# Queries in three block ranges, ScalarE scaling of the second normalisation, a padded 16-row product, a first slab in two transfers, and a new order

### What does this kernel compute?

```python
x = L0_attn_x_q                                   # 1 x 2048 x 128
x = x + 0.5 * ffn(layernorm(x), W_r, W_k, W_v, mu_r, mu_k)
x = x + attn(layernorm(x), w_q, w_k, w_v, w_o)    # 16 heads of 64, causal
x = x + 0.5 * ffn(layernorm(x), W_r, W_k, W_v, mu_r, mu_k)

def ffn(x, W_r, W_k, W_v, mu_r, mu_k):            # x_prev: x one row earlier, zeros first
    xr = mu_r * x + (1 - mu_r) * x_prev
    xk = mu_k * x + (1 - mu_k) * x_prev
    return sigmoid(xr @ W_r.T) * (square(relu(xk @ W_k.T)) @ W_v.T)
```

### What was edited?

Queries are projected for blocks 0 to 3, 4 to 7 and 8 to 15, in 3, 3 and 6 steps. The second normalisation of jobs 1 to 3 is scaled on ScalarE by activations, with a product on VectorE for the bias; the first normalisation of job 1 goes from ScalarE to VectorE. Blocks 0 to 3 of the input come in two transfers of two blocks, and the order of the loads is another. The product of the 16-row tile reads 128 columns of a padded tile instead of 16, and the rows past 16 are not read. The order of steps is new on every engine; the number of warm steps and products is the same (7 and 44).

```diff
-ACT_SCALED = [1, 2, 3]
+ACT_SCALED = {"a": [2, 3], "b": [1, 2, 3]}
...
-Q_BLOCKS = [(0, 8), (8, 16)]
+Q_BLOCKS = [(0, 4), (4, 8), (8, 16)]
 Q_HEADS = [range(0, 3), range(3, 6), range(6, 8), range(8, 11), range(11, 14), range(14, 16)]
-Q_USES = [(b0, b1, heads) for b0, b1 in Q_BLOCKS for heads in Q_HEADS]
+Q_USES = [(b0, b1, heads) for b0, b1 in Q_BLOCKS
+          for heads in (Q_HEADS if b1 - b0 > 4 else (range(0, 6), range(6, 11), range(11, 16)))]
 FOLDS = 2
...
 PROGRAMS = {
     "pe": """
-        warm warm warm warm T1 warm R K warm T1 V R K G T1 V warm T1 T2 R K G T2 V Q R Q Q Q Q Q T2 piece
-        piece K piece piece piece V piece row M piece piece scores M piece piece scores row piece piece T2
-        piece piece scores scores piece Q Q av piece piece scores Q scores piece av piece Q row av av piece
-        piece Q scores Q scores piece piece av scores av piece scores scores av row scores piece av piece av
...
+        warm warm T1 warm K R T1 V R K T1 warm T1 warm V G R K T2 warm G Q V T2 Q Q Q piece piece R piece
+        piece warm piece piece Q piece Q row piece T2 piece K piece scores row scores piece piece V piece
+        piece scores M scores piece av av piece scores piece scores row T2 piece av av piece piece scores Q
+        piece av Q av piece scores scores piece Q Q scores piece av Q scores row Q scores av av piece av
+        piece scores piece av piece av piece scores piece av piece scores piece scores piece scores piece M
...
     "act": """
-        wmix xT tanh scale relu xT scale tanh relu xT scale G xT T2 tanh relu G T2 Q tanh Q Q Q Q Q values
-        values T2 relu row M M row exp values T2 exp Q exp Q exp z Q row Q exp Q Q exp exp exp z exp exp row
...
+        wmix xT relu xT scale.a tanh tanh scale.a xT relu xT G tanh relu T2 G scale.b Q T2 Q Q tanh Q Q
+        scale.b Q row values T2 relu row exp exp exp M values exp scale.b z row T2 values exp values exp exp
+        Q Q z exp Q exp Q exp Q row Q exp exp exp z exp exp exp exp exp row exp M exp exp z exp exp exp exp
...
     "dve": """
-        stats.a scale.a stats.a shift stats.a stats.a shift update masks valid stats.b shift update scale.b
-        mix stats.b low scale.b mix low update Q stats.b Q Q Q scale.b Q Q piece piece piece low piece piece
-        neg update piece stats.b piece edge piece piece neg piece scale.b piece piece edge piece low masks
...
+        stats.a scale.a stats.a stats.a scale.a shift.a valid stats.a shift.a update stats.b mix update
+        scale.b stats.b masks mix shift.b low update Q Q low Q piece piece stats.b piece piece neg Q shift.b
+        piece piece piece Q Q piece neg piece piece low edge piece piece edge update piece stats.b low_p
...
-    ("act", "scale"): ACT_SCALED, ("dve", "shift"): ACT_SCALED,
-    ("dve", "scale.a"): [job for job in range(JOBS) if job not in ACT_SCALED],
+    ("act", "scale.a"): ACT_SCALED["a"], ("dve", "shift.a"): ACT_SCALED["a"],
+    ("act", "scale.b"): ACT_SCALED["b"], ("dve", "shift.b"): ACT_SCALED["b"],
+    ("dve", "scale.a"): [job for job in range(JOBS) if job not in ACT_SCALED["a"]],
+    ("dve", "scale.b"): [job for job in KEY_JOBS if job not in ACT_SCALED["b"]],
...
-        ze = sb("ze", [C, H, NB])
+        ze = sb("ze", [C, H + TB // NB - 1, NB])
...
-            slab(0)
+            for half in range(2):
+                sp.dma_start(xk[:, 2 * half:2 * half + 2, :], x_slab[:, 2 * half:2 * half + 2, :])\
+                    .then_inc(d_half[half], 16)
             sp.dma_start(mus[:, :], mu).then_inc(d_mu, 16)
             sp.dma_start(wf[:, :, :], w_ffn).then_inc(d_wf, 16)
+            for job in KEY_JOBS[1:]:
+                slab(job)
             sp.dma_start(tab[:, :], table).then_inc(d_tab, 16)
-            slab(1)
             sp.dma_start(wqk[:, :, :, :], w_qk).then_inc(d_qk, 16)
-            for job in KEY_JOBS[2:]:
-                slab(job)
             sp.dma_start(wvo[:, :, :, :], w_vo).then_inc(d_vo, 16)
...
-                        left = ze[:, h, :] if t == 2 else zo[:, t, h, :]
+                        left = ze[:, h:h + TB // NB, :].rearrange("c h r -> c (h r)") if t == 2 else zo[:, t, h, :]
                         mm = pe.matmul(bank[0:left.shape[1], i * MW:(i + 1) * MW], left, fo[:, h, :],
...
                 if step == "scale":
-                    act.wait_ge(s_nmr, ACT_SCALED.index(n) + 1)
-                    wait(act, s_t1, n - 1)
-                    for i, (src, to) in enumerate(tiles_of("a", n)):
-                        mm = act.activation(to, src, ACT.Identity, bias=nmr[:, n, i:i + 1], scale=rs[:, 0, n, i:i + 1])
-                    mm.then_inc(s_xna, 1)
+                    kind = rest[0]
+                    k = "ab".index(kind)
+                    act.wait_ge(s_nmr[kind], ACT_SCALED[kind].index(n) + 1)
+                    if kind == "a":
+                        wait(act, s_t1, n - 1)
+                    for i, (src, to) in enumerate(tiles_of(kind, n)):
+                        mm = act.activation(to, src, ACT.Identity, bias=nmr[:, k, n, i:i + 1],
+                                            scale=rs[:, k, n, i:i + 1])
+                    mm.then_inc(s_xna[kind], 1)
...
-                    elif n in KEY_JOBS:
+                    elif n in KEY_JOBS[1:]:
                         dve.wait_ge(d_x[n], 16)
-                    else:
+                    elif n in END_JOBS:
                         dve.wait_ge(s_acc, SUMS * (2 if n == END_JOBS[0] else 3))
                     tiles = tiles_of(kind, n)
                     for i in range(len(tiles)):
+                        if kind == "a" and n == 0 and i % 2 == 0:
+                            dve.wait_ge(d_half[i // 2], 16)
                         src = stat_input(kind, n, i)
                         mm = dve.bn_stats(bn[0:src.shape[0], k, n, i, :], src)
                     mm.then_inc(s_bn[kind], 1)
...
                 elif step == "shift":
 
-                    dve.wait_ge(s_rs["a"], n + 1)
-                    dve.scalar_tensor_tensor(nmr[:, n, :], mv[:, 0, n, :, 0], -1.0, rs[:, 0, n, :], ALU.mult, ALU.mult)\
-                        .then_inc(s_nmr, 1)
+                    kind = rest[0]
+                    k = "ab".index(kind)
+                    dve.wait_ge(s_rs[kind], n + 1)
+                    dve.scalar_tensor_tensor(nmr[:, k, n, :], mv[:, k, n, :, 0], -1.0, rs[:, k, n, :], ALU.mult,
+                                             ALU.mult).then_inc(s_nmr[kind], 1)
...
             pool.memset(fo[0:1, :, C:MW], 1.0).then_inc(s_set, 1)
+            pool.memset(ze[:, H:, :], 0.0).then_inc(s_set, 1)
```

More of the change, by code:

```diff
@@ L141 @@
     "pe": """
-        warm warm warm warm T1 warm R K warm T1 V R K G T1 V warm T1 T2 R K G T2 V Q R Q Q Q Q Q T2 piece
-        piece K piece piece piece V piece row M piece piece scores M piece piece scores row piece piece T2
-        piece piece scores scores piece Q Q av piece piece scores Q scores piece av piece Q row av av piece
-        piece Q scores Q scores piece piece av scores av piece scores scores av row scores piece av piece av
-        av piece scores piece av piece scores av piece scores piece piece scores av piece piece scores
@@ L147 @@
[L147 to L156, removed]
@@ L157 @@
-        scores av oproj scores scores av scores av scores av scores av av scores av scores scores oproj av
-        scores av av scores scores av scores av scores av oproj av av av av oproj oproj oproj T1 oproj K V R
-        T1 K R V
+        warm warm T1 warm K R T1 V R K T1 warm T1 warm V G R K T2 warm G Q V T2 Q Q Q piece piece R piece
+        piece warm piece piece Q piece Q row piece T2 piece K piece scores row scores piece piece V piece
+        piece scores M scores piece av av piece scores piece scores row T2 piece av av piece piece scores Q
@@ new lines @@
+        piece av Q av piece scores scores piece Q Q scores piece av Q scores row Q scores av av piece av
+        piece scores piece av piece av piece scores piece av piece scores piece scores piece scores piece M
+        piece piece av scores piece scores piece av row av scores piece av piece av piece scores piece av av
+        piece piece scores oproj oproj scores piece oproj piece av oproj scores piece scores piece oproj
+        piece scores scores oproj av scores piece av row scores av piece av scores piece av piece av scores
@@ new lines @@
+        av piece av piece av scores piece scores piece scores piece scores piece scores piece av piece
+        scores piece av piece scores piece av av piece row av scores scores av piece scores av av piece
+        scores piece av scores scores piece av piece av av scores piece piece scores scores piece piece av
+        scores piece scores piece av piece av piece scores scores av av scores av av row scores scores av
+        scores av scores piece scores av scores av av av scores av av av scores piece scores oproj oproj
@@ L160 @@
+        scores piece oproj scores oproj scores oproj piece oproj av piece piece av av piece piece scores
```

(65 more changed lines are left out.)

### What does the profiler show before the change?

The page is one execution under the profiler, slowest core; times in us unless marked ns, Lnnn a source line. Parts: engine busy times, 40 slices in busy tenths (PEclk is TensorE's granted clock), DMA queues, the critical chain, the costliest instruction groups (busy, mean ns, idle before and its releaser), DMA issues.

```text
span 198.4 us, 3917 instructions; the slowest of 8 cores (196.5 to 198.4 us)
## 1 busy us (share of the span) xinstructions
PE 185.3 (93%) x1039; PEld 147.8 (75%) x1041; DVE 153.7 (77%) x482; ACT 121.6 (61%) x297; POOL 81.4 (41%) x138
## 2 busy tenths in 40 slices
PE   7999887879899999999999999999999999999944
PEld 2467555846588888888888888899997678799933
DVE  0666297989999998999979986889857884667841
ACT  2247576583666976667475846585667647677321
POOL 6295332253321442526342633343444237468210
PEclk9999999999999999999999999999999999999975
DMA  4970000000000000000000000000000000000000
GB/s 96 271 304 3 5 0 0 2 5 0 0 14 6 0 0 3 0 10 8 3 0 0 0 0 4 2 0 2 3 0 0 3 2 0 0 5 0 3 0 26
DMA packets 2208, 3.88 MB, mean 20 GB/s; under 512 B 734, under 2 KB 1420, under 8 KB 1932
## 3 DMA queue, kind: packets, MB, share of 16 engines
q1 hardware_dynamic: 2188, 3.63, 5.9%
HBM read 3.35 MB, written 0.13 MB: 18 GB/s over the span
## 4 chain that ended last, share of the span: by engine, by line
PE 85%; DVE 7%; issue 3%; ACT 3%; POOL 0%; POOLq 0%; DVEq 0%; ACTq 0%
PE ps L565 9%; PE ps L600 9%; PE ps L589 9%; PE ps L601 9%; PE ps L604 8%; PE ps L591 8%; PE ps L590 8%; PE ps L618 5%; PE ps L479 5%; PE ps L553 3%; PE ps L512 3%; PE ps L507 2%; PE ps L519 2%; PE ps L543 2%; DVE xv L785 1%
## 5 line engine op out<-in xcount | busy, mean ns | idle before, releaser
L992 POOL TENSOR_TENSOR p_parts<-prob,p_parts 128x192 fp32r<-128x192 f32 (+8 forms) x88 | 52.9, 603 | 76.6 <-ACT p_parts L725 76.4
L724 ACT ACTIVATE prob<-ps 128x512 f32<-128x512 f32 (+8 forms) x88 | 46.4, 527 | 35.2 <-PE ps L591 10.2
L857 DVE TENSOR_REDUCE most<-ps 128x1 f32<-128x512 f32 (+3 forms) x86 | 51.6, 612 | 5.2 <-PE ps L565 3.7
L725 ACT ACTIVATE p_parts<-ps 128x512 fp32r<-128x512 f32 (+8 forms) x88 | 46.3, 526 | 0.0
L883 DVE TENSOR_TENSOR p_parts<-prob,p_parts 128x320 fp32r<-128x320 f32 (+8 forms) x88 | 38.1, 447 | 6.4 <-ACT p_parts L725 6.4
L600 PE MATMUL ps<-p_parts,vh 128*128 128x512 f32 (+8 forms) x88 | 32.2, 366 | 0.0
L589 PE MATMUL ps<-qh,xh 128*128 128x512 f32 (+8 forms) x88 | 32.2, 365 | 0.0
L601 PE MATMUL ps<-p_parts,vl 128*128 128x512 f32 (+8 forms) x88 | 31.3, 356 | 0.0
L591 PE MATMUL ps<-ql,xh 128*128 128x512 f32 (+8 forms) x88 | 31.2, 354 | 0.0
L590 PE MATMUL ps<-qh,xl 128*128 128x512 f32 (+8 forms) x88 | 31.2, 354 | 0.0
L604 PE MATMUL ps<-p_parts,vh 128*128 128x512 f32 (+8 forms) x88 | 31.1, 353 | 0.0
(11 more groups left out here) (117 smaller groups left out, 261.6 us busy)
## 6 DMA issues: line engine op xcount, KB each, us to landing
xk<-x_slab SPq DMA_DIRECT2D x4, 256.0 KB, 6.7
wqk<-w_qk SPq DMA_DIRECT2D x1, 1024.0 KB, 8.0
wvo<-w_vo SPq DMA_DIRECT2D x1, 1024.0 KB, 11.0
xo<-xk SPq DMA_DIRECT2D x16, 8.0 KB
wf<-w_ffn SPq DMA_DIRECT2D x1, 192.0 KB, 4.4
y<-xo SPq DMA_DIRECT2D x2, 64.0 KB, 1.6
qh<-mrow SPq DMA_DIRECT2D x7, 2.0 KB
xe<-xk SPq DMA_DIRECT2D x4, 2.0 KB
```

The source lines that it names most:

```text
L724: act.activation(prob[:, n % NE, off:end], bank, ACT.Exp, scale=SCALE)
L725: act.activation(ph[:, n % NP, off:end], bank, ACT.Exp, scale=SCALE).then_inc(s_ex, 1)
L857: dve.tensor_reduce(most[:, m % 2, tile, part:part + 1], ps[:, mx_bank((step, n)), 0:keys], AX.X, ALU.max).then_inc(s_rd, 1)
L992: pool.tensor_tensor(pl[tile], prob[whole], ph[tile].bitcast(F32), ALU.subtract).then_inc(s_pp, 1)
```

### How long did it take before?

| what | value |
|---|---|
| median of 3 runs | 200.16 us (199.54 to 200.37) |
| profiled execution | 200.17 us, span of its slowest core 198.4 us |
| spans of the cores | 196.5 to 198.4 us, clock 0.982 to 0.993 |
| TensorE busy | 185.3 us, 93% of the span |
| VectorE busy | 153.7 us, 77% |
| ScalarE busy | 121.6 us, 61% |
| GpSimd busy | 81.4 us, 41% |
| TensorE busy from 60 to 185 us | 125.00 us, VectorE 104.39 us |
| chain that ended last | TensorE 85%, VectorE 7%, ScalarE 3% |

### What happened to the run time?

The edit saved 1.1% of the run time.

The changed kernel takes 198.27 us (198.14 to 198.61, 4 runs) against 200.26 us (199.54 to 201.76, 4 runs): a ratio of 0.9893, with a 95% interval of 0.9859 to 0.9927. That is 2.1 us less (1.5 to 2.8), where 3.4 us were forecast; 198.27 us lies in the range, on its slow side. In some executions of these kernels two to four cores run at a lower clock and the time is some 16 us longer; all comparisons here are among the undisturbed ones.

A forecast was written before the change was run, and what follows sets the result against it. The prediction took TensorE to bound the kernel, with no idle time from 60 to 185 us. Its terms summed as -1.0 - 2.7 - 1.7 + 2.0 = -3.4 us, so 196.8 us, with a range of 193.8 to 199.3.

The forecast's parts named there:

- What bounds the kernel: TensorE, with no idle time from 60 to 185 us; filling its earlier gaps or shortening its work comes off the end.
- First term: At the start: fewer warm-up products ahead of the first transpose and the slab in halves, about 1.0 us gained.
- Second term: 20 to 60 us: first pieces and scores no longer wait for the second job, one scaling goes to ScalarE; 2.7 us gained.
- Third term: Padded product of the 16-row tile: about 0.29 us less in each of six uses, 1.7 us in all.
- Fourth term: Queries of blocks 0 to 7: 32 products of 68 columns instead of 16 of 136, a cost of 2 us.
- The other side: Short query products cost the full 4 us, VectorE waits return the earlier work: 201.5 us; slower by over 0.5%, chance 0.06.

### Why was the prediction right in direction and range, and its gain too large by over a microsecond?

The kernel got 2.1 us faster (ratio 0.9893, 0.9859 to 0.9927). The main cause is the order that the narrower query blocks allow: the products of the first pieces start at 36.1 us instead of 41.7, among the query products of blocks 4 to 7, and TensorE is idle for 3.75 us before 60 us instead of 6.62. With the queries of blocks 0 to 7 all put ahead of the pieces again, and all else left changed, the kernel took 1.001 (0.9954 to 1.0067) of the time before, and the first scores came 2.7 us later, 2.0 of them by this edit, as the second T2 was 0.7 us late in that execution. The idle time from 20 to 60 us was 4.04 us then, for 2.84 in the changed kernel and 6.01 in the kernel before; which part of the new order took away the other 2.0 us was not tried by itself. The padded product adds the other part of the gain, and the dearer query products take most of it back on TensorE.

**What bounds the kernel, TensorE from 60 us on: right.** It is busy for 125.00 us before and 124.99 us after of the 125 us from 60 to 185 us. The last weighted sum starts 2.2 us earlier, and this is what less idle time and less work of TensorE add up to (the sum is below).

**First term, 1.0 us from an earlier first transpose: the step that failed.** The transpose did come earlier, by 1.0 us on the mean of the cores, as forecast. The first T2, the transpose whose output serves as keys, came 0.8 us earlier, but the second T2 only 0.1 us. What failed is that each microsecond at the first transpose is one at the end.

One reason is the input. In both orders VectorE's update of the first job stands behind the statistics of the third and the fourth, and those need their slabs. In the changed kernel, core 4 has its first transpose 1.45 us later than core 2 and its first T2 0.55 us earlier. Core 2, then core 4 (timeline rows):

```profile
7.59 0.63 PE L492 MATMUL ps<-ident,xn 128*128 128x128 f32 x4
...
10.77 0.87 DVE L781 BATCH_NORM_STATS2 bn<-xk 128x6 f32<-128x128 f32 x4 [2.12 <-DMA xk<-x_slab]
...
13.65 0.86 DVE L781 BATCH_NORM_STATS2 bn<-xk 128x6 f32<-128x128 f32 x4
...
16.34 1.90 POOL L980 TENSOR_TENSOR wqd<-wqk 128x1024 f32<-128x1024 f32 x1
16.40 1.85 DVE L804 SCALAR_TENSOR_TENSOR nmr<-mv,rs 128x4 f32<-128x4 f32 x1 [1.47 <-POOL rs L961]
...
18.18 0.68 DVE L828 SCALAR_TENSOR_TENSOR gated<-gate,ps 128x512 f32<-128x512 f32 x1
18.20 1.90 POOL L980 TENSOR_TENSOR wkd<-wqk 128x1024 f32<-128x1024 f32 x1
...
18.89 1.75 DVE L831 SCALAR_TENSOR_TENSOR xk<-gated,xk 128x512 f32<-128x512 f32 x1
...
26.50 0.63 PE L532 MATMUL ps<-ident,xv 128*128 128x128 f32 x4 [0.56 <-issue]
```

```profile
9.04 0.63 PE L492 MATMUL ps<-ident,xn 128*128 128x128 f32 x4 [1.54 <-DVE xn L796]
...
13.03 0.86 DVE L781 BATCH_NORM_STATS2 bn<-xk 128x6 f32<-128x128 f32 x4
...
18.26 1.75 DVE L831 SCALAR_TENSOR_TENSOR xk<-gated,xk 128x512 f32<-128x512 f32 x1
...
25.95 0.60 PE L532 MATMUL ps<-ident,xv 128*128 128x128 f32 x4
```

On all eight cores the update ends 7.0 us behind the start of the fourth job's statistics, whatever the first transpose did. On five of them TensorE has slack: it idles for 0.56 us right ahead of the first T2, and the chain of waits goes through the landing of the second or third slab and not through the first transpose. Core 2:

```profile
3.06 7.68 DMA xk<-x_slab
...
10.77 0.88 DVE bn L781 x4
```

The other three (0, 4 and 6) have no slack: there the second half of the first slab lands late, the first transpose starts at 8.8 to 9.1 us, and TensorE works from it to the first T2 with 0.2 us idle at most. Even so their first T2 is the earliest of the eight, 25.7 to 26.0 us. Core 4:

```profile
1.19 4.18 DMA xk<-x_slab
...
9.04 0.63 PE ps L492 x4
```

So a core whose first transpose is early hands the wait on to its next slab. In the kernel before, the chain goes through the first transpose on six of eight cores, the slowest among them: it was on the path that the prediction read, and the next slab close behind it was not looked at. With the first slab back in one transfer the first transpose was 0.3 us later and the first T2 0.6 us earlier, as the fourth job's statistics began 0.5 us earlier; that is one execution, without an interval. A run with a longer warm-up, meant to move the transpose by 1.2 us, moved it by 0.35 us and settled nothing.

The other reason lies between the first and the second T2, which are 5.8 us apart on the mean of the cores for 5.1 before. GpSimd's step on the variance takes 1.62 us beside VectorE's mixing products where it took 0.23, and the scaling ahead of the second T2 takes 1.64 us on ScalarE where VectorE takes 1.11. Rows of core 2 of the changed kernel, then of core 2 with this scaling back on VectorE:

```profile
27.68 1.62 POOL L957 TENSOR_SCALAR ve<-mv 128x4 f32<-128x4 f32 x1 [1.36 <-DVE mv L786]
...
27.81 1.40 DVE L817 SCALAR_TENSOR_TENSOR xm<-xd,mus,xkT 128x512 f32<-128x512 f32 x2
...
30.66 1.64 ACT L640 ACTIVATE xv<-xk,nmr,rs 128x127 f32<-128x127 f32 x4 [0.67 <-DVE nmr L804]
```

```profile
30.47 1.11 DVE L796 TENSOR_SCALAR xv<-xk,mv,rs 128x127 f32<-128x127 f32 x4 [1.26 <-POOL rs L961]
```

With the scaling back on VectorE the second T2 starts at 31.23 us instead of 32.00, and the first T2 where it did (26.14, 26.21). So the part that moved work off VectorE took most of the early start away again. It gave as much back later: with the scaling on VectorE the stretch from the first scores to the last weighted sum took 0.8 us longer.

A further hold sits ahead of the first T2. In the new order the first job's update runs beside GpSimd's subtractions over 1,024 columns and takes 1.75 us; in the kernel before it took 0.69:

```profile
18.47 0.69 DVE L818 SCALAR_TENSOR_TENSOR xk<-gated,xk 128x512 f32<-128x512 f32 x1
```

Between the two slow rows lies a product on VectorE (18.18 us, 0.68 us long) that reads PSUM and is not held. The Trainium skill, SBUF — State Buffer, section "SBUF: two separate sides", has a VectorE operation with two inputs in SBUF and a GpSimd operation that reads SBUF take turns at one pair of ports, each for a whole instruction. By that rule, the trace agrees: 1.85 us for a product of four columns is the length of the 1.90 us subtraction beside it. With the subtractions cut to one column per head pair (the fold then takes weights that were not subtracted from) the update took 0.69 us and ended 1.9 us earlier and the first T2 came 0.7 us earlier, but the spans of the cores fell by 0.6 us only and the ratio, 0.9899 (0.9857 to 0.9941) for 0.9893, does not show it.

**Second term, 2.7 us from pieces ahead of the later queries and a scaling moved to ScalarE: right in size, with one of its two reasons shown and the rest of the new order not tried.** Idle time before 60 us fell by 2.9 us, forecast 2.7. The pieces have their part: with the queries all ahead of them 1.2 us of idle time from 20 to 60 us were back, and the whole gain was gone. The scaling that moved to ScalarE has little: with that put back the mean span changed by 0.1 us, and the ratio was 0.9935 (0.9917 to 0.9953), up to 0.8 us slower with intervals that overlap. The 1.0 us of the earlier start was to come on top of this, and did not.

**Third term, 1.7 us from the padded product: right.** With this edit alone the kernel before has its stretch from the first scores to the last weighted sum shortened by 1.6 us (134.98 for 136.55) and the mean span by 1.4 us; the ratio of 0.9899 (0.9793 to 1.0004) is too wide to add to that.

**Fourth term, 2 us for the narrower query products: 2.4 us on TensorE, close by luck.** The 2 us were the middle between a half-width product that costs as much as a full one (4 us) and one that costs half. The first is what the traces show: within the changed kernel 68 columns cost 0.111 us a record (7.12 us for 64) and 136 columns 0.104 (3.32 us for 32), so 32 records more are an estimated 3.6 us. The query products take only 2.4 us more, 10.44 for 8.04, because in the kernel before 26 of its 64 records stood in a stretch broken by waits and took 0.149 us each, the others 0.110. Two heads in one product (the second with the weights of the first) take 2.5 us of this away, and the kernel gets faster by 0.6 us by the ratio and 1.0 us by the spans: in the gaps before 60 us a product more costs little.

So the sum on TensorE, up to the last weighted sum, is -2.9 idle, -1.6 padded, +2.4 queries, which is -2.1 us where 2.2 us less are seen; the other products changed by a few tenths either way. The forecast sum had -3.7, -1.7, +2.0. The difference is mostly the start, counted on top of the gaps: the warm-up products are as many as before, so an earlier first transpose can pay only as less idle time, and that was counted already. From the last weighted sum to the end 0.5 us are lost again.

**The other side, 201.5 us, with the query products at the full 4 us and the earlier work given back as waits for VectorE: did not come.** The price was the full one and the way to 201.5 us still was not taken, since waits for VectorE behind 60 us aren't seen: TensorE has 20.00 of 20 us from 60 to 80 us, with VectorE at 18.31.

### What carries over to other kernels?

An earlier first step is worth only what the next shared wait lets through: follow it, on several cores, to the step that starts the saturated stretch, before counting it. A gain read at one point is not the same gain at the next if the new order moved work across that point. Where in-order engines are filled by a fixed list, splitting a stage so that its consumer can start between the halves can pay even when the split costs TensorE time, as here in a stretch with 6 us of gaps. The 16-column weight operand of this kernel was worth padding to 128, 1.6 us for six uses in float32, as the extra output rows need not be read; other types and widths were not tried.

### What was not expected of the hardware?

The narrow weights have shorter loads and dearer products. In the kernel before and in the changed one (source view, load rows: shortest, median, longest in ns):

```profile
L618 PEld LDWEIGHTS ps<-fo,ze x32: 92/96/99, 152.0 to 173.3; 128*16 128x16 f32 x32
```

```profile
L623 PEld LDWEIGHTS ps<-fo,ze x32: 186/191/193, 148.1 to 154.3; 128*128 128x128 f32 x32
```

The load row doubles from 96 to 191 ns, and six records still take 0.67 us instead of 0.77, with 0.24 instead of 0.43 us for the product behind them. Here a load's own row says nothing of the distance between products.

The granted clock at the end adds up to a microsecond to a core by the moment of its fall. Two cores of the kernel before, core 0 and core 6, start their last weighted sum at 185.27 and 185.23 us and end at 197.46 and 198.39 us. The clock falls from 1.00 to 0.50 (2.4 to 1.2 GHz) at 194.8 us on the one and at 191.5 us on the other, after TensorE was busy for 1.9 of the 4 us from 188 to 192 us on both:

```profile
core 0: us, PE busy (x) PEld busy (x) DVE busy (x) ACT busy (x) POOL busy (x), PEclk, DMA share, GB/s
190.00:198.00 8.00, 2.51 (x17) 1.83 (x15) 1.92 (x7) 1.36 (x6) 0.80 (x2) 0.80 0.06 16
```

```profile
core 6: us, PE busy (x) PEld busy (x) DVE busy (x) ACT busy (x) POOL busy (x), PEclk, DMA share, GB/s
190.00:198.00 8.00, 3.79 (x17) 2.86 (x15) 1.90 (x7) 1.47 (x6) 0.80 (x2) 0.59 0.06 16
```

The same 17 records take 2.51 us on one and 3.79 us on the other. In the changed kernel the clock falls on every core by 191.6 us, and the way from the last weighted sum to the end is 13.0 us on the mean of the cores, 12.6 before, where the fall came by 192.4 us on four cores and at 194.5 to 194.8 on four. This takes 0.5 of the 2.2 us back on the mean; on the slowest cores, which had the early fall in both kernels (13.2 us before, 13.1 after), it takes nothing.
